# Cross-attention with image tokens on one core: the order of the last three tiles

## The chip, the core and the metric

One Trainium2 chip, one of its cores. The metric is the device time in microseconds (us) of one execution of the program. The engines are TensorE (PE), VectorE (DVE), ScalarE (ACT), GpSimd (POOL) and the DMA queues, here issued by SyncE (SP). They run side by side and wait for each other by semaphores.

## What is computed

Eight batches of 512 rows (`x`, 320 wide) attend to 64 context tokens of width 512; 60 of these are text, 4 are image tokens. There are 20 heads of 16. Shortened from the reference:

```python
q, k_t, v_t = heads(x @ W_q), heads(text @ W_k), heads(text @ W_v)
probs_t = softmax(q @ k_t.T * scale)                       # 60 text tokens
text_out = probs_t @ v_t
k_ip, v_ip = heads(ip @ W_k_ip), heads(ip @ W_v_ip)        # 4 image tokens
qsem = l2norm(probs_t @ text)                              # one vector of 512 a row and head
fused = q @ k_ip.T * scale + 0.5 * (qsem @ l2norm(ip).T)
probs_ip = softmax(fused) * spatial_mask
out = (text_out + probs_ip @ v_ip) @ W_out + b_out + x
```

## The kernel before, in words

The 4096 rows are 32 tiles of 128 rows (t = 0 to 31), four a batch. Each tile has five units of four heads, so there are 160 units (u), and unit u belongs to tile u // 5. For a unit TensorE computes scores into `sc_ps`, VectorE takes maxima, ScalarE the exponents (`e_sb`), TensorE transposes them (`et_ps`, copied by ScalarE) and multiplies them with a table `tab` into `gv_ps`. From `gv_ps` VectorE's `quadratic` (L796) sums up the squared norm of qsem, and ScalarE's `copy_fin` (L636) takes the head outputs, their sums and the semantic scores to `fin`. Every engine runs one loop over `slot(u)`, written out by hand, in which the stages of several units lie beside each other.

When all five units of a tile are done, its own steps follow, which the code calls by the index g of `POST`: tiles 0 to 27 in pairs, tiles 28 to 31 alone. `PLAIN` is 16, the index of tile 30, and `PLAIN + 1` that of tile 31. These steps are:

- `clamp(g)` on VectorE: a guard (L959), a maximum (L962), the reciprocal of the sums `rsum` (L963).
- `normalize(g)` on GpSimd (L523): the text part of `mixed`. It signals `attn_made`.
- `norms(g)` on ScalarE: logarithm (L726) and exponent (L728), which give the inverse norm `rnorm`.
- `fuse` and `centre`: multiply by `rnorm`, add the image scores, take the maximum, subtract it. Up to tile 29 these are GpSimd's L531, L534 and L540 with VectorE's maximum L941 between them. For tiles 30 and 31 VectorE does all four (L969, L972, L974, L976).
- `weights(g)` on ScalarE (L733): the exponent `ipe`.
- `weigh`: sum, reciprocal and product with the mask into `mixed`. Up to tile 28 the product is GpSimd's (L548, L552), for tiles 29 to 31 all is VectorE's (L983, L985, L987). It signals `pip_made`.

Then a tile goes through the out projection. TensorE transposes `mixed` (`attn_transposes`, L1106, which waits for `attn_made` and `pip_made`). ScalarE copies the transpose as its high part (`attn_high`, L641), VectorE subtracts that from the transpose for the low part (`attnT_lows`, L893), TensorE adds up nine products (`out_project`, L1128: high by high, high by low, low by high, over three blocks of rows), VectorE adds the residual (`add_residual`, L900) and SyncE stores the tile (L374). TensorE takes these tasks from the table `MISC`, one a slot: `("at", 0, t)` are the transposes of tile t and `("o", 0, t)` its products, the first five in that slot and the other four in the next. Their results go in turn to the two banks of `mi_ps` (`misc_bank`), and a task waits until the task two before it in the same bank has been read (`bank_released`). With ALL_UNITS = 160 and HALF_UNITS = 10 the end of the table is: transposes of tile 28 in slot 155, its products in 157; tile 29's in 158 and 160; tile 30's in 159 and 162.

Tile 31 has its own code: `last_attn_transposes` (L1135) for two blocks, and `last_products` (L1143 to L1150), which transposes the third block late (L1145), with the copies L746 and L748 on ScalarE and the low part L1008 on VectorE. Its last product (L1150) is taken in full precision and needs no low part. TensorE's order at the end is: slots 160, 161, 162, `last_attn_transposes`, slot 163, `last_products`. VectorE's is: `centre(30)` after slot 158, `weigh(30)` after slot 159, slot 160, then `clamp(31)`, low parts of tile 30, `centre(31)`, `weigh(31)`, low part of tile 31, residuals of tiles 29, 30 and 31 (tiles' numbers stand here for g).

Semaphores count up and each engine's order is fixed, so an instruction that waits holds up all that stands behind it on its engine.

## Time and profile before

| what | us |
|---|---|
| median of 3 runs | 313.21 |
| range of the runs | 312.33 to 313.55 |
| the profiled execution | 312.51 |
| its span, first to last instruction | 310.7 |
| TensorE busy | 300.6 (97%) |
| VectorE busy | 270.9 (87%) |
| ScalarE busy | 273.1 (88%) |
| GpSimd busy | 211.7 (68%) |

A row of a timeline has the start and the length in us, the engine, the line of the kernel, the operation, what it writes and reads, the shapes and the count of instructions merged in it; in brackets is the idle time of the engine in front of it and the instruction that ended it. Instructions of one engine overlap a little at their ends. Several tensors share one place in memory and appear by the name of the place (`place_ctxT`, `place_wq`, `place_w`). A row of the chain has start, length, engine, what is written, line and count.

### The profile page before, as it was taken

To read this page: it belongs to the slowest core of one execution; us is meant where nothing else is said; L and a number is where in the kernel's file an instruction comes from. 1 tells how busy PE (TensorE), PEld (TensorE's weight loads), DVE (VectorE), ACT (ScalarE), POOL (GpSimd) and SP (SyncE) were. 2 spreads that over 40 slices of the span, in tenths; PEclk is the share of its full clock that TensorE was granted. 3 is DMA by queue.
4 is the path that set the end of the run, shared out by engine and by line. 5 is a ranking of instruction groups with operands and counts; after the bars stand their busy time and mean duration, and the time that the engine had idled before them with its cause. 6 is when DMAs were issued, how large, how long until landed. Compare 5 with 4: busy or idle time off the path is not lost.

```text
span 310.7 us, 8849 instructions
## 1 busy us (share of the span) xinstructions
PE 300.6 (97%) x2306; PEld 291.4 (94%) x2306; DVE 270.9 (87%) x1867; ACT 273.1 (88%) x1160; POOL 211.7 (68%) x373
## 2 busy tenths in 40 slices
PE   7899999999999999999999999999999999998976
PEld 6897989989999999999999999999999999998964
DVE  7848878888898989998898889888989899998895
ACT  3647789999999999999999999999999999999941
POOL 3055457688977797879787896879777977675200
PEclk9999999999999999999999999999999999999999
DMA  6992000000010212021202020110102120010011
GB/s 216 338 287 55 4 1 13 1 3 21 20 58 25 63 36 63 24 66 32 66 22 66 31 57 34 30 58 26 51 24 63 36 65 23 24 32 22 23 43 65
DMA packets 15129, 17.01 MB, mean 55 GB/s; under 512 B 2592, under 2 KB 14536, under 8 KB 15080
## 3 DMA queue, kind: packets, MB, share of 16 engines
q1 hardware_dynamic: 15040, 16.38, 17.8%
q8 instruction: 20, 0.33, 0.5%
q14 instruction: 29, 0.24, 0.2%
q10 hardware_dynamic: 40, 0.07, 0.1%
HBM read 10.55 MB, written 5.24 MB: 51 GB/s over the span
## 4 chain that ended last, share of the span: by engine, by line
PE 87%; DVE 4%; ACT 4%; DMA 2%; POOL 1%; issue 1%; SPq 1%; POOLq 0%
PE gv_ps L1093 25%; PE mi_ps L1128 13%; PE mi_ps L1052 12%; PE sc_ps L1072 11%; PE et_ps L1080 10%; PE mi_ps L1106 3%; PE mi_ps L1030 2%; ACT e_sb L627 2%; DMA x_nat<-in_x 2%; PE gv_ps L1210 2%; DVE place_ctxT L796 1%; PE gv_ps L1177 1%; PE sc_ps L1189 1%; PE mi_ps L1032 1%; PE mi_ps L1236 1%; PE et_ps L1210 1%
## 5 line engine op out<-in xcount | busy, mean ns | idle before, releaser
L627 ACT ACTIVATE e_sb<-sc_ps,negmax 128x60 f32<-128x60 f32 x640 | 152.3, 352 | 5.0 <-DVE negmax L788 3.7
L796 DVE CUSTOM_DVE_ANT_0 place_ctxT<-gv_ps,e_sb 128x60 f32<-128x60 f32 x640 | 100.9, 214 | 16.9 <-PE gv_ps L1093 15.3
L1093 PE MATMUL gv_ps<-tab,place_w 128*128 128x160 f32 x640 | 113.3, 299 | 0.1
L1093 PEld LDWEIGHTS gv_ps<-tab,place_w 128*128 128x128 f32 x640 | 94.0, 189 | 1.6 <-ACT place_w L645 0.7
L1072 PE MATMUL sc_ps<-km,qs 128*128 128x256 f32 x320 | 76.8, 321 | 0.0
L645 ACT COPY place_w<-et_ps 128x256 f32<-128x256 f32 x160 | 68.4, 428 | 0.3
L788 DVE TENSOR_REDUCE negmax<-sc_ps 128x4 f32<-128x240 f32 x160 | 63.6, 397 | 0.0
L1080 PE MATMUL et_ps<-ident,e_sb 128*128 128x128 f32 x320 | 61.7, 274 | 1.7 <-ACT e_sb L627 1.3
L796 DVE DVE_READ_ACCUMULATOR2_ANT quad<- 128x1 f32 x640 | 53.0, 83 | 0.0
L636 ACT COPY fin<-gv_ps 128x80 f32<-128x80 f32 x160 | 43.7, 273 | 7.1 <-DVE quad L796 5.9
L1072 PEld LDWEIGHTS sc_ps<-km,qs 128*128 128x128 f32 x320 | 48.2, 191 | 0.2 <-issue 0.2
L423 POOL TENSOR_TENSOR km<-ktok,group_mask 128x512 fp32r<-128x512 f32 x40 | 41.3, 1040 | 9.6 <-DVE ktok L852 6.1
L503 POOL TENSOR_TENSOR qs<-q_full,qs 64x256 fp32r<-64x256 f32 x60 | 43.8, 730 | 4.8
L1080 PEld LDWEIGHTS et_ps<-ident,e_sb 128*128 128x128 f32 x320 | 42.2, 141 | 4.1 <-ACT e_sb L627 3.5
L501 POOL CAST qs<-q_full 64x256 fp32r<-64x256 f32 x60 | 23.6, 393 | 24.9 <-ACT q_full L605 22.9
L523 POOL TENSOR_TENSOR mixed<-fin,place_ctxT 128x640 f32<-128x640 f32 (+1 forms) x18 | 21.6, 1202 | 15.4 <-DVE place_ctxT L963 9.7
L787 DVE COPY sip<-sc_ps 128x12 f32<-128x12 f32 x160 | 26.2, 164 | 1.0 <-PE sc_ps L1072 0.5
L1128 PE MATMUL mi_ps<-wo_parts,attnT 128*128 128x320 f32 x120 | 22.8, 312 | 0.0
L900 DVE TENSOR_TENSOR place_w<-mi_ps,x_nat 128x320 f32<-128x320 f32 x31 | 14.9, 484 | 5.3 <-PE mi_ps L1128 5.3
L1128 PE MATMUL mi_ps<-wo_parts,attnT_low 128*128 128x320 f32 x60 | 19.1, 323 | 0.0
L1052 PE MATMUL mi_ps<-xl,wq_hi 128*128 128x256 f32 (+1 forms) x96 | 19.0, 279 | 0.0
L436 POOL COPY tab<-g_sb 60x315 f32<-60x315 f32 x32 | 14.2, 444 | 6.5 <-POOL tab L436 2.8
(180 smaller groups left out, 557.5 us busy)
## 6 DMA issues: line engine op xcount, KB each, us to landing
x_nat<-in_x SPq DMA_DIRECT2D x16, 320.0 KB, 3.2
out<-place_w SPq DMA_DIRECT2D x32, 160.0 KB, 1.8
place_ctx<-in_ctx SPq DMA_DIRECT2D x4, 256.0 KB, 3.9
place_w<-in_L_xattn_W_v SPq DMA_DIRECT2D x1, 640.0 KB, 7.7
place_w<-in_L_xattn_W_k SPq DMA_DIRECT2D x1, 640.0 KB, 9.6
place_w<-in_L_xattn_W_k_ip SPq DMA_DIRECT2D x1, 640.0 KB, 9.5
place_w<-in_L_xattn_W_v_ip SPq DMA_DIRECT2D x1, 640.0 KB, 11.1
place_ctxT<-in_L_xattn_W_out SPq DMA_DIRECT2D x1, 640.0 KB
```

The lines of the kernel that those rows point to most:

```text
L423: g.tensor_tensor(km[:, b % 2, c].rearrange("p s (j t) -> p s j t", t=TOK), ktok[:, :, c, TOK * b:TOK * b + TOK].unsqueeze(2).to_broadcast ...
L503: g.tensor_tensor(qs[other, half % 2, c, :], q_full[own, m, :], qs[own, half % 2, c, :].bitcast(F32), ALU.subtract).then_inc(q_part, 1)
L627: last = nc.scalar.activation(e_sb[:, slot, TOK * j:TOK * j + T], sc_ps[:, bank, TOK * j:TOK * j + T], ACT.Exp, bias=negmax[:, slot, j:j + 1])
L636: nc.scalar.copy(fin[:, t % TILES, GROUP * c:GROUP * c + GROUP, :], ps[:, :, T:TABW]).then_inc(fin_copied, 1)
L645: nc.scalar.copy(eT[:, u % TRING, :], et_ps[:, u % 2, 0:2 * P]).then_inc(eT_copied, 1)
L788: v.tensor_reduce(negmax[:, u % ERING, :], ps[:, :, 0:T], AX_X, ALU.max, negate=True).then_inc(max_done, 1)
L796: last = v.tensor_tensor_reduce(out=junk[:, u % 2, j, 0:T], in0=gv_ps[:, u % 2, TABW * j:TABW * j + T], in1=e_sb[:, u % ERING, TOK * j:TOK ...
L1052: last = mm(to, w, xx, start=n == 0, stop=n == len(steps) - 1)
L1072: last = mm(sc_ps[:, u % 2, 0:GROUP * TOK], q, km[:, parity, c, part, :], start=part == 0, stop=part == 1)
L1080: last = tr(et_ps[:, u % 2, P * r:P * r + P], e_sb[:, u % ERING, P * r:P * r + P], ident[:])
L1093: last = mm(gv_ps[:, u % 2, 2 * TABW * r:2 * TABW * r + 2 * TABW], eT[:, u % TRING, P * r:P * r + P], tab[:, b % 2, h:h + 2, :].rearrange( ...
L1128: last = mm(ps, steps[n][0], steps[n][1], start=n == 0, stop=n == len(steps) - 1)
```

## The change

Four things change, all behind unit 156.

In `MISC` the products of tile 29 move from slot 160 to 159 and the transposes of tile 30 from slot 159 to 160, so the products stand in front of the transposes. The products of tile 30 now go to a bank of their own, `BANKS[3]` (`out_bank`).

Tile 30's multiplication, addition, subtraction and weight product go to GpSimd (`fuse`, `centre`, `weigh`, then `normalize` of tile 31 behind them). VectorE keeps tile 30's maximum (after slot 159) and its sum and reciprocal, which now stand behind the first two steps of `clamp(31)`.

The reciprocal of `clamp` becomes a function of its own, `sum_reciprocal`. VectorE's order from `clamp(31)` on: sum and reciprocal for tile 30, `sum_reciprocal(31)`, `centre(31)`, residual of tile 29, `weigh(31)`, low parts of tile 30, low part of tile 31, residuals of 30 and 31. On ScalarE tile 30's exponent moves from behind slot 159 to behind slot 160, and `norms(31)` in front of `attn_high(30)`.

On TensorE the ten products with high parts of tiles 30 and 31 come first, then the transpose of tile 31's third block, the three low ones of tile 30, the two low ones and the last one of tile 31.

```diff
@@ -286,7 +286,7 @@
             MISC[at], MISC[at + 2] = ("at", 0, t), ("o", 0, t)
             at += 5 if t + 2 < SINGLE else 3
             MISC[at], MISC[at + 2] = ("at", 0, t + 1), ("o", 0, t + 1)
-        for t, at, after in zip(range(SINGLE, ALL_TILES - 1), (5, 8, 9), (2, 2, 3)):
+        for t, at, after in zip(range(SINGLE, ALL_TILES - 1), (5, 8, 10), (2, 1, 2)):
             MISC[ALL_UNITS - HALF_UNITS + at], MISC[ALL_UNITS - HALF_UNITS + at + after] = ("at", 0, t), ("o", 0, t)
 
         U_AT, U_PARTS = (1, 2, 4, 6, 9), (0, 2, 4, 1, 3)
@@ -303,6 +303,12 @@
         def misc_bank(task):
 
             return MISC_ORDER.index(task) % 2
+
+        def out_bank(t):
+
+            if t == ALL_TILES - 2:
+                return BANKS[3][:, 0:C]
+            return mi_ps[:, misc_bank(("o", 0, t)), 0:C]
 
         def attn_parts(t):
 
@@ -548,7 +554,7 @@
                 nc.gpsimd.tensor_tensor(ipw[:, tiles], iprec[:, tiles],
                                         mask_sb[:, t % TILES:t % TILES + n].unsqueeze(2).to_broadcast([P, n, HEADS]),
                                         ALU.mult).then_inc(ipw_made, 1)
-                pool.wait_ge(ipw_made, g + 1)
+                pool.wait_ge(ipw_made, min(g + 1, PLAIN))
                 nc.gpsimd.tensor_tensor(
                     mixed[:, tiles, C:C + IPCOLS].rearrange("p t (h n) -> p t h n", n=NDIF), ipe[:, tiles, :, 0:NDIF],
                     ipw[:, tiles].unsqueeze(3).to_broadcast([P, n, HEADS, NDIF]), ALU.mult).then_inc(pip_made, 1)
@@ -580,6 +586,9 @@
                 fuse(g)
                 centre(g)
             normalize(PLAIN)
+            fuse(PLAIN)
+            centre(PLAIN)
+            weigh(PLAIN)
             normalize(PLAIN + 1)
 
 
@@ -736,10 +745,10 @@
                 slot(u)
                 if u == ALL_UNITS - 2:
                     norms(PLAIN)
-                if u == ALL_UNITS - 1:
+                if u == ALL_UNITS:
                     weights(PLAIN)
+            norms(PLAIN + 1)
             attn_high(ALL_TILES - 2)
-            norms(PLAIN + 1)
             weights(PLAIN + 1)
 
             act.wait_ge(last_done, 1)
@@ -960,19 +969,22 @@
                                        op0=ALU.mult, op1=ALU.mult).then_inc(guard_made, 1)
                 dve.wait_ge(guard_made, g + 1)
                 v.tensor_tensor(quadc[:, ring(g)], quad[:, ring(g)], guard[:, ring(g)], ALU.max).then_inc(quadc_made, 1)
-                v.reciprocal(rsum[:, ring(g)], ssum).then_inc(rsum_made, 1)
+
+            def sum_reciprocal(g):
+
+                v.reciprocal(rsum[:, ring(g)], fin[:, ring(g), :, FINW - 1]).then_inc(rsum_made, 1)
 
             def centre(g):
 
-                tiles, steps = ring(g), 3 * (g - PLAIN)
+                tiles = ring(g)
                 dve.wait_ge(rnorm_made, g + 1)
                 v.tensor_tensor(semn[:, tiles], fin[:, tiles, :, 0:NDIF],
                                 rnorm[:, tiles].unsqueeze(3).to_broadcast([P, 1, HEADS, NDIF]), ALU.mult).then_inc(end_step, 1)
-                dve.wait_ge(end_step, steps + 1)
+                dve.wait_ge(end_step, 1)
                 v.tensor_tensor(fused[:, tiles, :, 0:NDIF], semn[:, tiles], sip[:, tiles], ALU.add).then_inc(end_step, 1)
-                dve.wait_ge(end_step, steps + 2)
+                dve.wait_ge(end_step, 2)
                 v.tensor_reduce(ipmax[:, tiles], fused[:, tiles], AX_X, ALU.max).then_inc(end_step, 1)
-                dve.wait_ge(end_step, steps + 3)
+                dve.wait_ge(end_step, 3)
                 v.tensor_tensor(ipd[:, tiles], fused[:, tiles], ipmax[:, tiles].unsqueeze(3).to_broadcast([P, 1, HEADS, NIP]),
                                 ALU.subtract).then_inc(ipd_made, 1)
 
@@ -995,20 +1007,25 @@
                     weigh(PLAIN - 1)
                 if u == ALL_UNITS - 3:
                     clamp(PLAIN)
-                if u == ALL_UNITS - 2:
-                    centre(PLAIN)
+                    sum_reciprocal(PLAIN)
                 if u == ALL_UNITS - 1:
-                    weigh(PLAIN)
+                    dve.wait_ge(fused_made, PLAIN + 1)
+                    v.tensor_reduce(ipmax[:, ring(PLAIN)], fused[:, ring(PLAIN)], AX_X, ALU.max).then_inc(ipmax_made, 1)
 
             clamp(PLAIN + 1)
+            dve.wait_ge(ipe_made, PLAIN + 1)
+            v.tensor_reduce(ipsum[:, ring(PLAIN)], ipe[:, ring(PLAIN)], AX_X, ALU.add).then_inc(ipsum_made, 1)
+            dve.wait_ge(ipsum_made, PLAIN + 1)
+            v.reciprocal(iprec[:, ring(PLAIN)], ipsum[:, ring(PLAIN)]).then_inc(iprec_made, 1)
+            sum_reciprocal(PLAIN + 1)
+            centre(PLAIN + 1)
+            add_residual(out_bank(ALL_TILES - 3), ALL_TILES - 3)
+            weigh(PLAIN + 1)
             attnT_lows(ALL_TILES - 2)
-            centre(PLAIN + 1)
-            weigh(PLAIN + 1)
             dve.wait_ge(last_hi, 1)
             v.tensor_tensor(last_attnT_low[:, 0:2 * P], LAST_ATTN[:, 0:2 * P], last_attnT[:, 0:2 * P].bitcast(F32),
                             ALU.subtract).then_inc(last_lo, 1)
-            for t in (ALL_TILES - 3, ALL_TILES - 2):
-                add_residual(mi_ps[:, misc_bank(("o", 0, t)), 0:C], t)
+            add_residual(out_bank(ALL_TILES - 2), ALL_TILES - 2)
             add_residual(LAST_OUT, ALL_TILES - 1)
 
 
@@ -1117,11 +1134,11 @@
 
             def out_project(t, part):
 
-                ps = mi_ps[:, misc_bank(("o", 0, t)), 0:C]
+                ps = out_bank(t)
                 if part == 0:
                     pe.wait_ge(attnT_lo, t + 1)
                     before = bank_released(("o", 0, t))
-                    if before:
+                    if before and t < ALL_TILES - 2:
                         pe.wait_ge(*before)
                 steps = out_steps(t // TILES, *attn_parts(t))
                 for n in (range(5) if part == 0 else range(5, len(steps))):
@@ -1134,21 +1151,6 @@
                 for c in range(2):
                     last = tr(LAST_ATTN[:, P * c:P * c + P], mixed[:, (ALL_TILES - 1) % ARING, P * c:P * c + P], ident[:])
                 last.then_inc(last_done, 1)
-
-            def last_products():
-
-                steps = out_steps(B - 1, last_attnT, last_attnT_low)
-                pe.wait_ge(last_hi, 1)
-                for k in range(4):
-                    mm(LAST_OUT, steps[k][0], steps[k][1], start=k == 0, stop=False)
-                pe.wait_ge(pip_made, len(POST))
-                tr(LAST_IP, mixed[:, (ALL_TILES - 1) % ARING, 2 * P:3 * P], ident[:]).then_inc(last_done, 1)
-                pe.wait_ge(last_lo, 1)
-                for k in range(4, 6):
-                    mm(LAST_OUT, steps[k][0], steps[k][1], start=False, stop=False)
-                pe.wait_ge(last_hi, 2)
-                mm(LAST_OUT, last_ip[0:OUT_ROWS], u_nat[0:OUT_ROWS, B - 1], start=False, stop=True).then_inc(out_done, 1)
-
 
             def idle_products(n):
 
@@ -1301,11 +1303,29 @@
                 if not early and u < ALL_UNITS:
                     table_products(u)
 
-            for u in range(ALL_UNITS + 3):
+            for u in range(ALL_UNITS + 2):
                 slot(u)
             last_attn_transposes()
-            slot(ALL_UNITS + 3)
-            last_products()
+
+            t = ALL_TILES - 2
+            steps, last_steps = out_steps(B - 1, *attn_parts(t)), out_steps(B - 1, last_attnT, last_attnT_low)
+            pe.wait_ge(attnT_hi, t + 1)
+            for n, k in enumerate((0, 1, 2, 3, 6, 7)):
+                mm(out_bank(t), *steps[k], start=n == 0, stop=False)
+            pe.wait_ge(last_hi, 1)
+            for k in range(4):
+                mm(LAST_OUT, *last_steps[k], start=k == 0, stop=False)
+            pe.wait_ge(pip_made, len(POST))
+            tr(LAST_IP, mixed[:, (ALL_TILES - 1) % ARING, 2 * P:3 * P], ident[:]).then_inc(last_done, 1)
+            pe.wait_ge(attnT_lo, t + 1)
+            for n, k in enumerate((4, 5, 8)):
+                last = mm(out_bank(t), *steps[k], start=False, stop=n == 2)
+            last.then_inc(out_done, 1)
+            pe.wait_ge(last_lo, 1)
+            for k in range(4, 6):
+                mm(LAST_OUT, *last_steps[k], start=False, stop=False)
+            pe.wait_ge(last_hi, 2)
+            mm(LAST_OUT, last_ip[0:OUT_ROWS], u_nat[0:OUT_ROWS, B - 1], start=False, stop=True).then_inc(out_done, 1)
 
 
 # ---- launch: one core; inputs and output as the reference has them ----
```

## Rows read from the trace of the kernel before

**Rows 1.** The page: span, and TensorE's granted clock in 40 slices.
```profile
span 310.7 us, 8849 instructions
...
PEclk9999999999999999999999999999999999999999
```

**Rows 2.** The chain that ended last: start us, length us, work.
```profile
302.60 1.32 PE mi_ps L1128 x9
...
306.61 0.12 PE sc_ps L1145
...
307.29 0.61 PE et_ps L1150 x2
...
307.93 0.49 DVE place_w L900
```

**Rows 3.** TensorE's timeline: start us, length us, instruction, idle time before.
```profile
298.33 0.70 PE L1093 MATMUL gv_ps<-tab,place_w 128*128 128x160 f32 x4
...
299.19 0.71 PE L1093 MATMUL gv_ps<-tab,place_w 128*128 128x160 f32 x4
302.08 0.52 PE L1106 MATMUL mi_ps<-ident,mixed 128*128 128x128 f32 x3 [2.18 <-DVE mixed L987]
```

**Rows 4.** VectorE's timeline of the end.
```profile
298.48 0.50 DVE L969 TENSOR_TENSOR place_wq<-fin,place_ctxT 128x60 f32<-128x60 f32 x1
...
299.54 0.24 DVE L976 TENSOR_TENSOR place_wq<-place_wq,place_ctxT 128x80 f32<-128x80 f32 x1
299.70 0.48 DVE L900 TENSOR_TENSOR place_w<-mi_ps,x_nat 128x320 f32<-128x320 f32 x1
...
300.65 0.55 DVE L893 TENSOR_TENSOR attnT_low<-mi_ps,attnT 128x384 fp32r<-128x384 f32 x1
...
301.89 0.21 DVE L796 CUSTOM_DVE_ANT_0 place_ctxT<-gv_ps,e_sb 128x60 f32<-128x60 f32 x1
...
302.83 0.19 DVE L959 SCALAR_TENSOR_TENSOR place_ctxT<-fin 128x20 f32<-128x20 f32 x1 [0.29 <-ACT fin L636]
...
303.78 0.56 DVE L969 TENSOR_TENSOR place_wq<-fin,place_ctxT 128x60 f32<-128x60 f32 x1
...
305.48 0.24 DVE L983 TENSOR_REDUCE place_ctxT<-place_ctxT 128x20 f32<-128x80 f32 x1 [0.34 <-ACT place_ctxT L733]
...
306.06 0.28 DVE L987 SCALAR_TENSOR_TENSOR mixed<-place_ctxT,mask_sb 128x60 f32<-128x60 f32 x1
306.26 0.42 DVE L1008 TENSOR_TENSOR xl<-sc_ps,xh 128x256 fp32r<-128x256 f32 x1
```

**Rows 5.** GpSimd's timeline, steps of tiles 28, 29, 30 and 31.
```profile
289.01 0.22 POOL L548 TENSOR_TENSOR ipw<-place_ctxT,mask_sb 128x20 f32<-128x20 f32 x1
289.31 0.29 POOL L552 TENSOR_TENSOR mixed<-place_ctxT,ipw 128x60 f32<-128x60 f32 x1
291.06 0.30 POOL L531 TENSOR_TENSOR place_wq<-fin,place_ctxT 128x60 f32<-128x60 f32 x1 [1.46 <-ACT place_ctxT L711]
291.43 0.31 POOL L534 TENSOR_TENSOR place_wq<-place_wq,sip 128x60 f32<-128x60 f32 x1
292.71 0.33 POOL L540 TENSOR_TENSOR place_wq<-place_wq,place_ctxT 128x80 f32<-128x80 f32 x1 [0.97 <-DVE place_ctxT L941]
298.14 0.76 POOL L523 TENSOR_TENSOR mixed<-fin,place_ctxT 128x320 f32<-128x320 f32 x1 [5.10 <-DVE place_ctxT L963]
303.50 0.76 POOL L523 TENSOR_TENSOR mixed<-fin,place_ctxT 128x320 f32<-128x320 f32 x1 [4.60 <-DVE place_ctxT L963]
```

**Rows 6.** ScalarE's timeline of the end.
```profile
299.39 0.48 ACT L641 CAST attnT<-mi_ps 128x384 fp32r<-128x384 f32 x1 [0.57 <-PE mi_ps L1106]
...
302.57 0.23 ACT L636 COPY fin<-gv_ps 128x80 f32<-128x80 f32 x1 [1.57 <-DVE quad L796]
...
305.17 0.27 ACT L733 ACTIVATE place_ctxT<-place_wq 128x80 f32<-128x80 f32 x1 [1.43 <-DVE place_wq L976]
305.35 0.35 ACT L746 CAST xh<-sc_ps 128x256 fp32r<-128x256 f32 x1
```

## The prediction

> **What bounds the kernel now.** Read first the page's span and clock [rows 1]: the span is 310.7 us, and TensorE was granted full speed (2.4 GHz) in all 40 slices, so nothing below is a matter of its clock. The profiled execution took 312.51 us, 1.8 us of it outside the span, and the median of the three runs is 313.21 us, 0.7 us above it; the runs themselves lie 1.2 us apart. The sum below is made against 312.51 us and the difference is then carried to the median. Over the whole kernel TensorE sets the pace, but the diff touches only tiles 29 to 31, after unit 156, so only the last 12 us of the span can move.
>
> Read next the chain that ended last [rows 2]. From 302.08 us to 307.90 us it is TensorE without a break worth naming: tile 30's transposes, nine out products of tile 29 (1.32 us, so 0.147 us each), then tile 30's and tile 31's. Only 0.49 us of VectorE and, up to 310.7 us, the last store follow it. Then TensorE's own timeline [rows 3]: in front of those transposes it stood idle for 2.18 us, and what ended that was tile 30's last step on VectorE (`weigh`). Tile 29's products stand behind the transposes in TensorE's order and waited with them. Last, VectorE's timeline [rows 4]: from the end of unit 157's `quadratic` (298.57 us) on it is never idle until 302.5 us. It spends 298.57 to 299.78 us on tile 30's `centre`, then tile 28's residual, unit 158, tile 29's low parts, tile 30's `weigh`, and only at 301.89 us unit 159, whose products had been done since 299.9 us [rows 3]. So both the gap on TensorE and the late last unit come from one queue, VectorE's.
>
> **The change part by part.** (a) Tile 30's `centre` leaves VectorE, and with it four instructions, 298.57 to 299.70 us on its queue. Coming back is one maximum, the shape of L983 (0.24 us). GpSimd takes the multiplication, the addition, the subtraction and the two weight steps: 0.30, 0.31, 0.33, 0.22 and 0.29 us by the same instructions for tiles 28 and 29 [rows 5], with about 0.07 us between dependent ones and 0.08 us for a hand-over from VectorE. GpSimd is free for it: its one instruction here, `normalize` (0.76 us), runs from 298.14 to 298.90 us [rows 5], and on either side it waits about 5 us. So the fused scores are there at 298.90 + 0.30 + 0.07 + 0.31 = 299.55 us (a little overlap taken off).
>
> VectorE now goes: residual of tile 28 from 298.57 to 299.05 us (0.48 us); unit 158, whose products end at 299.03 us [rows 3], to 299.68 us (four instructions of 0.14 us net and the tail); tile 29's low parts, which must wait for ScalarE's copy that ends at 299.39 + 0.48 = 299.87 us [rows 6], from 299.90 to 300.45 us; the maximum to 300.61 us; unit 159 to 301.17 us. GpSimd subtracts from 300.69 to 301.02 us, ScalarE takes the exponent (0.27 us) to 301.32 us and then unit 159's copy (0.23 us) to 301.50 us. It ended at 302.80 us before [rows 6]. **The last unit is 1.3 us earlier.**
>
> (b) Tile 29's products go in front of tile 30's transposes and into the gap: low parts at 300.45 us, nine products, done at about 302.05 us. That takes 1.32 us out of the stretch behind the transposes. They move past nothing else on TensorE, and the bank they write needs tile 28's residual, done at 299.05 us.
>
> (c) Tile 30's transposes do not become earlier, they become later. The sum and reciprocal of `weigh` now stand on VectorE behind `clamp(31)`, which waits for the copy of unit 159. From 301.50 us: guard and maximum to 301.94 us (0.44 us, an estimate from L959's 0.19 us [rows 4], two such steps and a hand-over), sum and reciprocal to 302.39 us (0.58 us from L983 to L987 [rows 4], less the overlap), and GpSimd's two weight steps with their hand-over 0.08 + 0.22 + 0.07 + 0.29 to 303.06 us. The transposes start at about 303.15 us, against 302.08 us [rows 3]. Queued behind them are everything of tiles 30 and 31 on TensorE. Without any other wait TensorE would end at 307.90 + 1.07 - 1.32 = 307.65 us; the gain of (b) is nearly eaten.
>
> (d) Tile 31's `normalize` stands behind these steps on GpSimd: 303.03 to 303.80 us, against 304.26 us before. Tile 31's first two transposes follow to 304.25 us (an estimate of 0.38 us from the 0.52 us of three [rows 3]), in the shadow of ScalarE's copy of tile 30's transposes (303.70 to 304.20 us, 0.49 us).
>
> (e) TensorE then has ten products of high parts in a row, 1.47 us from 304.25 us: 305.72 us. They need tile 31's high parts, which ScalarE has after its exponent for tile 31 (0.27 us) and the copy (0.35 us) [rows 6], at 304.70 us. Then one transpose (0.12 us [rows 2]), three low products (0.44 us), two (0.29 us) and the last, unsplit one (0.61 us [rows 2]): 307.18 us.
>
> Can VectorE keep up? Its `centre(31)` starts at about 302.5 us (303.78 us before), and here is the cost that the numbers of rows 4 hide. The first step of `centre` took 0.50 and 0.56 us, where one of 80 elements with the same two operands in SBUF (L976) took 0.24 us. Both times it ended 0.08 us after the end of GpSimd's `normalize` (298.98 beside 298.90, 304.34 beside 304.26) [rows 4, 5]. So a VectorE instruction that reads two operands from SBUF waits for the GpSimd instruction beside it. In the changed kernel all of `weigh(30)` and `normalize(31)` run beside `centre(31)`: its first step ends at about 302.77 us, its second with the weight step at 303.13 us, the maximum (untouched) at 303.39 us, the subtraction at 303.95 us, behind `normalize`. Unhindered the four would end at 303.5 us. Both values come to the same, because ScalarE has the transposes' copy in front of the exponent until 304.20 us: exponent to 304.42 us, then sum, reciprocal and product as before (from the exponent's end at 305.44 us to 306.34 us, 0.90 us [rows 4, 6]) to 305.32 us, tile 30's low parts to 305.75 us, tile 31's to 306.08 us. The first is needed at 305.84 us and the second at 306.28 us. Tile 29's residual (0.48 us) lies in front of this, in the wait for the exponent. TensorE is last, by 0.1 to 0.2 us. The Trainium skill, page "SBUF — State Buffer", section "Who interferes with whom", says that a VectorE instruction with two SBUF inputs contends with a GpSimd instruction that reads SBUF, and that whoever comes first keeps the shared pair for its whole instruction. The trace agrees for VectorE as the loser; for GpSimd as the loser no row shows a price, and that side of the rule is the third rival.
>
> (f) Nothing is added at the end: residual of tile 31 from 307.21 us instead of 307.93 us [rows 2], tile 30's residual before it in the 0.6 us that the last products take, and the store as before, 2.28 us from the residual's end (308.42 us) to the end of the span.
>
> The sum: 307.93 - 307.21 = 0.72 us less. 312.51 - 0.72 = 311.8 us for such an execution, and 313.21 - 0.72 = **312.5 us** for the median. About 0.5% (1.57 us) is what a measurement of this kernel can tell from no change; the forecast lies well inside.
>
> **The rivals.** First, GpSimd holds VectorE off over two instructions in a row, since it starts the next before VectorE gets its turn: `centre`'s second step ends after `normalize`, at 303.9 us, the fourth at 304.43 us, the exponent at 304.73 us, tile 29's residual at 304.83 us, `weigh` at 305.7 us, tile 31's low parts at 306.45 us, and the end is 0.45 us earlier than before rather than 0.72 us: 312.8 us. For it: GpSimd's records follow each other at 0.07 us or less. Against: the 0.50 us step got in at once.
>
> Second, the whole wait of 2.18 us goes: 311.0 us. For it speaks that the waiting products of tile 29 are gone from behind it. Against it speaks (c): the releaser of the transposes moves from 301.98 to 303.06 us.
>
> Third, slower than before: the hand-overs on GpSimd. Everything of tile 30 now hangs on its two weight steps, and ScalarE's exponent for tile 31 stands behind the copy that waits for them. If VectorE's `centre` takes the port first and each of GpSimd's steps waits for it (0.2 to 0.3 us each, the time of the VectorE step), the weights come at 303.8 us instead of 303.06 us, the exponent at 305.2 us, `weigh(31)` at 306.1 us, the low parts of 30 and of 31 behind it at 306.95 us, and TensorE ends at 306.95 + 1.22 = 308.2 us (1.22 us from the end of L1008 at 306.68 us [rows 4] to 307.90 us): 0.3 us slower, 313.5 us. It decides from the point where `weigh(31)` ends after 305.86 us, because tile 30's low parts (0.42 us) now stand between it and tile 31's. That is 0.54 us behind the forecast.
>
> Fourth, the change does not do what it says: ScalarE's and GpSimd's hand-overs are long enough that VectorE waits for the fused scores or the exponent as long as it worked on them before. Then the end stays where it is, 313.2 us. For it: seven hand-overs between engines where there were three. Against: every wait of VectorE up to unit 159 is placed above behind work that ends later anyway, the fused scores (299.55 us) by 0.9 us.
>
> **How the numbers follow.** Forecast 0.58; first rival 0.20; second 0.06; third 0.12; fourth 0.04. The low end is the gain if VectorE and TensorE both go through without a wait, 1.02 us (`weigh(31)` at 305.32 instead of 306.34 us), with 0.4 us of scatter of a median of such runs: 311.8 us. The high end is the third rival: 313.5 us. Only the second rival (0.05 of its 0.06) would be faster by over 0.5%; slower by over 0.5% needs the third at five times its price: 0.02. The rest, 0.93, is within 0.5%.
>
> **What would show it.** In the profile after: unit 159's `fin` copy ending at 301.5 us; tile 29's products at 300.5 us, before the transposes; tile 30's transposes later than before, at about 303.15 us, released by GpSimd and not by VectorE; `centre(31)` on VectorE stretched beside `normalize(31)`; ten products in a row from about 304.25 us; residual of tile 31 at about 307.2 us. The prediction is wrong if the transposes start before 302.5 us, if the ten products start after 305 us, or if VectorE waits for GpSimd before unit 159.

## The result and the profile after

The changed kernel takes 311.88 us (median of 13 executions, 311.56 to 312.81 us) against 313.09 us before (13 executions, 312.13 to 313.55 us). The ratio is 0.9968 with a 95% interval of 0.9957 to 0.9978: some 1.0 us faster, or 0.3% (the two medians lie 1.21 us apart). That is less than the 0.5% that the prediction counted as visible, but the interval doesn't reach 1. The forecast was 0.72 us less, 312.5 us, in a range of 311.8 to 313.5 us.

The profiled execution took 311.56 us, with a span of 309.7 us. In it unit 159's table products start at 298.63 us, before at 299.19 us [rows 3]. This 0.56 us arose in the first 28 us, where both kernels have the same code and wait for their loads; from the first exponent (33.15 us before, 32.60 us after) to unit 159 both take 266.03 us within 0.01 us. To compare the ends, 0.56 us is added to the times of after below. The measure of the end is called S here and in all runs: from the start of unit 159's table products to the start of tile 31's residual. Before it is 307.93 - 299.19 = 8.74 us, after 306.89 - 298.63 = 8.26 us. So the profiled ends differ by 0.48 us only, while the times differ by 1.0 us; the profiled pair makes up the rest with its starts, and whether the other executions do so too is the first question of the experiments.

TensorE's timeline of after (start us, length us, line and operation, in brackets the idle time):

```profile
298.63 0.71 PE L1110 MATMUL gv_ps<-tab,place_w 128*128 128x160 f32 x4
299.95 0.85 PE L1145 MATMUL mi_ps<-wo_parts,attnT 128*128 128x320 f32 x4 [0.61 <-DVE attnT_low L902]
...
302.64 0.52 PE L1123 MATMUL mi_ps<-ident,mixed 128*128 128x128 f32 x3 [1.09 <-issue]
303.30 0.44 PE L1152 MATMUL sc_ps<-ident,mixed 128*128 128x128 f32 x2
303.72 0.85 PE L1314 MATMUL et_ps<-wo_parts,xh 128*128 128x320 f32 x4
304.42 0.46 PE L1314 MATMUL et_ps<-u_all,xh 128*128 128x320 f32 x2
304.71 0.75 PE L1317 MATMUL et_ps<-wo_parts,xh 128*128 128x320 f32 x4
305.30 0.27 PE L1319 MATMUL sc_ps<-ident,mixed 128*128 128x128 f32 x1
```

The wait of 2.18 us [rows 3] has become two, 0.61 us in front of tile 29's products and 1.09 us in front of tile 30's transposes (L1123). VectorE's and GpSimd's timelines of the same stretch:

```profile
301.84 0.22 DVE L981 TENSOR_TENSOR place_wq<-fin,place_ctxT 128x60 f32<-128x60 f32 x1
302.09 0.22 DVE L984 TENSOR_TENSOR place_wq<-place_wq,sip 128x60 f32<-128x60 f32 x1
302.35 0.24 DVE L986 TENSOR_REDUCE place_ctxT<-place_wq 128x20 f32<-128x80 f32 x1
302.62 0.72 DVE L988 TENSOR_TENSOR place_wq<-place_wq,place_ctxT 128x80 f32<-128x80 f32 x1
...
306.89 0.49 DVE L909 TENSOR_TENSOR place_w<-et_ps,x_nat 128x320 f32<-128x320 f32 x1 [0.35 <-PE et_ps L1328]
```

```profile
301.94 0.22 POOL L554 TENSOR_TENSOR ipw<-place_ctxT,mask_sb 128x20 f32<-128x20 f32 x1 [1.50 <-DVE place_ctxT L1019]
302.24 0.29 POOL L558 TENSOR_TENSOR mixed<-place_ctxT,ipw 128x60 f32<-128x60 f32 x1
302.50 0.75 POOL L529 TENSOR_TENSOR mixed<-fin,place_ctxT 128x320 f32<-128x320 f32 x1
```

Of the four steps of `centre(31)` only the last is stretched, 0.72 us instead of the 0.24 us of L976 [rows 4]: it started 0.12 us after GpSimd's `normalize(31)` and ended 0.09 us after it.

The chain that ended last in after (start us, length us, engine, what is written, line) now runs through this GpSimd work:

```profile
301.49 0.29 DVE place_ctxT L1019
...
301.94 0.22 POOL ipw L554
...
302.54 0.72 POOL mixed L529
303.26 0.04 issue
303.30 0.44 PE sc_ps L1152 x2
303.74 1.13 PE et_ps L1314 x6
304.88 0.59 PE et_ps L1317 x4
305.46 0.11 PE sc_ps L1319
```

### The profile page after: what moved, and what is told of

Its sections match the earlier page's. It is cut to its first block, busy times and chain, and to the rows that moved or that the text cites. A ratio compares the mean times of both kernels' runs of the same rounds, so it can differ in the third digit from the quotient of the medians.

```text
span 309.7 us, 8850 instructions
## 1 busy us (share of the span) xinstructions
PE 300.8 (97%) x2306; PEld 291.5 (94%) x2306; DVE 270.0 (87%) x1863; ACT 272.9 (88%) x1160; POOL 212.7 (69%) x378
## 4 chain that ended last, share of the span: by engine, by line
PE 86%; ACT 5%; DVE 4%; POOL 2%; DMA 1%; issue 1%; SPq 0%; POOLq 0%; DVEq 0%
PE gv_ps L1110 25%; PE mi_ps L1069 12%; PE mi_ps L1145 12%; PE sc_ps L1089 11%; PE et_ps L1097 10%; ACT e_sb L636 3%; PE mi_ps L1123 3%; PE mi_ps L1047 2%; PE gv_ps L1212 2%; DMA place_ctx<-in_ctx 1%; PE gv_ps L1179 1%; PE sc_ps L1191 1%; PE mi_ps L1238 1%; PE mi_ps L1049 1%; DVE place_ctxT L805 1%; PE et_ps L1212 1%
## 5 line engine op out<-in xcount | busy, mean ns | idle before, releaser
L805 DVE DVE_READ_ACCUMULATOR2_ANT quad<- 128x1 f32 x640 | 52.2, 82 | 0.0
L1145 PEld LDWEIGHTS mi_ps<-wo_parts,attnT 128*128 128x128 f32 x120 | 18.0, 188 | 1.1 <-DVE attnT_low L902 1.1
```

The costliest lines, as they stand in the source:

```text
L805: last = v.tensor_tensor_reduce(out=junk[:, u % 2, j, 0:T], in0=gv_ps[:, u % 2, TABW * j:TABW * j + T], in1=e_sb[:, u % ERING, TOK * j:TOK ...
L1145: last = mm(ps, steps[n][0], steps[n][1], start=n == 0, stop=n == len(steps) - 1)
```

## The experiments

The theory after the comparison was: the end is 0.48 us shorter as worked out, by the three parts together, and the rest of the gain is either scatter of the start or something that one profile doesn't show. The rivals were that one part alone is the gain, or that the changed program starts faster. Every run is timed against the kernel before on the same chip, and each execution has its mean granted clock beside its time.

### The two kernels again

No edit in either.

> The kernel before, unchanged, as a control. The stretch S, from the start of unit 159's table products to the start of tile 31's residual, is 8.74 us in the trace of before (299.19 to 307.93 us). Theory: S is 8.74 us again within 0.1 us, the ratio is 1.000 within 0.002, and what the two first traces show ahead of unit 156 (0.57 us) is scatter of the start that comes and goes. Rival: the start is the same in every execution of one program; then this kernel's unit 159 products start at 299.2 us again.

> The changed kernel again. In its first trace S is 8.26 us (298.63 to 306.89 us), 0.48 us less than before, while the time fell by about 1.0 us. Theory: S is 8.26 us again, unit 159's products start anywhere within 298.6 to 299.6 us, and the ratio over these runs is 0.9975 to 0.9985 (0.5 to 0.8 us). Rival: the program of the changed kernel also starts faster, by some 0.5 us each time; then the ratio is 0.9968 again and unit 159's products start at 298.6 us again.

The kernel before against itself: ratio 0.9997 (0.9986 to 1.0008), median 312.71 us. The changed kernel: 0.9972 (0.9961 to 0.9983), median 311.94 us, S 8.26 us again, and unit 159's products now at 299.36 us. So the start is scatter, and the gain is 0.9 us again all the same, more than the theory's 0.5 to 0.8 us. The answer was in the control's trace, whose S is 9.81 us, not 8.74 us. Its stretches of 1 us (busy us of each engine with its count; PEclk, the third number from the end of a row, is the granted clock) and the timeline of TensorE with the last residual:

```profile
core 0: us, PE busy (x) PEld busy (x) DVE busy (x) ACT busy (x) POOL busy (x), PEclk, DMA share, GB/s
...
301.00:302.00 1.00, 0.13 (x1) 0.16 (x2) 0.93 (x8) 0.00 (x0) 0.00 (x0) 1.00 0.31 109
302.00:303.00 1.00, 1.00 (x8) 1.00 (x8) 0.67 (x9) 0.61 (x2) 0.00 (x0) 0.87 0.00 0
303.00:304.00 1.00, 1.00 (x6) 1.00 (x5) 1.00 (x4) 0.44 (x2) 0.70 (x1) 0.50 0.00 0
304.00:305.00 1.00, 1.00 (x5) 1.00 (x5) 0.82 (x4) 0.04 (x1) 0.05 (x1) 0.50 0.06 16
305.00:306.00 1.00, 1.00 (x6) 0.96 (x6) 0.67 (x3) 0.23 (x1) 0.00 (x0) 0.50 0.00 0
306.00:307.00 1.00, 1.00 (x7) 0.91 (x7) 0.52 (x3) 0.37 (x1) 0.00 (x0) 0.93 0.00 0
```

```profile
298.98 0.71 PE L1093 MATMUL gv_ps<-tab,place_w 128*128 128x160 f32 x4
...
301.87 0.52 PE L1106 MATMUL mi_ps<-ident,mixed 128*128 128x128 f32 x3 [2.18 <-DVE mixed L987]
302.14 0.93 PE L1128 MATMUL mi_ps<-wo_parts,attnT 128*128 128x320 f32 x4
302.87 0.74 PE L1128 MATMUL mi_ps<-wo_parts,attnT_low 128*128 128x320 f32 x2
...
304.20 1.27 PE L1128 MATMUL mi_ps<-wo_parts,xh 128*128 128x320 f32 x4
...
308.79 0.49 DVE L900 TENSOR_TENSOR place_w<-et_ps,x_nat 128x320 f32<-128x320 f32 x1 [0.96 <-PE et_ps L1150]
```

After the same wait of 2.18 us TensorE's clock fell to half (0.50 of 2.4 GHz, that is 1.2 GHz) from about 302.7 to 306.1 us, and a product that adds 0.147 us at full clock added 0.27 us. The first profile happened to show an execution without this [rows 1]. The mean clock tells the two kinds apart: 0.998 to 1.0 without the fall, 0.994 or 0.995 with it. (A mean of 0.999 can come from behind the last product, where nothing is lost: in the trace of after the clock falls at about 308.8 us, 1.9 us after TensorE's last work.) Only the profiled executions show where the fall lies; for the others it is read from the mean. Over all executions of the kernel before in these studies (the control and the ones that ran beside the experiments) 42 were at full clock, mean 312.50 us, and 60 had the fall, mean 313.21 us. Of the changed kernel's 25 executions 22 were at full clock, mean 311.92 us, and 3 had the fall, mean 312.78 us; none of these 3 was profiled.

### The wait of before, filled

```diff
                 if kind == "at":
+                    if index == ALL_TILES - 2:
+                        for _ in range(16):
+                            tr(BANKS[0][:, 0:P], ident[:], ident[:])
                     attn_transposes(index)
```

> The kernel before with 16 transposes of the identity (about 0.11 us each, 1.8 us) put into TensorE's wait of 2.18 us, into a bank that nobody reads any more; nothing else differs. In the control two kinds of executions stood side by side: 7 of 12 at full clock (mean 312.46 us) and 5 with a mean clock of 0.995 (313.22 us), whose trace shows TensorE at half speed from 302.9 to 306.1 us, after the wait. Theory: the idle time is what brings the drop; filled, every execution has clock 1.0, S stays 8.74 us, the median is 312.45 us and the ratio 0.999. Rival: the drop comes of the executions, not of the idle time; then about half of them are at 0.995 again.

Measured: 12 of 12 executions at full clock, S 8.74 us, median 312.34 us, ratio 0.9977 (0.9966 to 0.9988). Work that computes nothing made the kernel before 0.7 us faster, where 0.999 was expected, about 0.3 us. Beside it 21 of 35 executions of the kernel before had the fall and took 0.70 us longer, so the clock is worth 0.42 us of the 0.68 us between the means. The other quarter of a microsecond has no cause on record: S is the same, and the filled kernel's mean of 312.31 us lies 0.19 us below the 312.50 us of the kernel before at full clock. Differences of this size between the means of two programs are not readings of their ends. TensorE's timeline:

```profile
299.58 1.91 PE L1298 MATMUL sc_ps<-ident 128*128 128x128 f32 x16
301.92 0.52 PE L1106 MATMUL mi_ps<-ident,mixed 128*128 128x128 f32 x3 [0.43 <-issue]
302.20 0.83 PE L1128 MATMUL mi_ps<-wo_parts,attnT 128*128 128x320 f32 x4
```

Nothing else of the end moved, so the idle time is what brings the fall. Idle time alone doesn't settle it, since with it 42 of 102 executions kept the full clock.

### Only tile 29's products in front

```diff
-        ... (5, 8, 9), (2, 2, 3)):
+        ... (5, 8, 10), (2, 1, 2)):
```

with `out_bank` for tile 30's products; all else as before.

> Only tile 29's products in front of tile 30's transposes (with tile 30's products in a bank of their own); VectorE keeps all of tile 30's steps. Theory: the products fill the wait (301.25 to 302.6 us on the scale of before), the transposes start 0.6 us later than before and their low part is ready at 304.0 us, which is when TensorE got to them before: S is 8.7 us within 0.1 us, no gain. Rival: the moved 1.32 us of products are the gain by themselves; then S is about 7.5 to 8.2 us.

Measured: S 8.99 us, ratio 0.9990 (0.9979 to 1.0001), and 11 of 11 executions at full clock, mean 312.55 us, so at full clock no gain (before 312.50 us). The theory's "no gain" holds, but S missed its 8.7 us within 0.1 us. As it said, the products run at 301.31 us and the transposes start at 302.73 us, 0.6 us later than before. But VectorE was done with tile 30's low parts only at 304.33 us (expected 304.0 us), and TensorE then waited 1.16 us for them, a new wait in the place of the old. What this part brings is that a wait of 2.18 us becomes two, of 1.35 and 1.16 us, behind which none of the 11 executions lost its clock.

```profile
301.31 0.85 PE L1134 MATMUL mi_ps<-wo_parts,attnT 128*128 128x320 f32 x4 [1.35 <-DVE attnT_low L899]
...
304.38 0.86 PE L1134 MATMUL et_ps<-wo_parts,xh 128*128 128x320 f32 x4 [1.16 <-DVE u_all L899]
```

### Only the GpSimd part

Against the changed kernel the table, the bank and TensorE's last order are those of before. VectorE's order has to differ too, since tile 29's products now come late:

```diff
             centre(PLAIN + 1)
-            add_residual(out_bank(ALL_TILES - 3), ALL_TILES - 3)
-            weigh(PLAIN + 1)
             attnT_lows(ALL_TILES - 2)
+            weigh(PLAIN + 1)
...
+            add_residual(out_bank(ALL_TILES - 3), ALL_TILES - 3)
             add_residual(out_bank(ALL_TILES - 2), ALL_TILES - 2)
```

> Only tile 30's steps on GpSimd and VectorE's and ScalarE's new orders; on TensorE tile 29's products stay behind tile 30's transposes and the products of tiles 30 and 31 keep their order. Theory: unit 159's copy is 1.3 us earlier, but the transposes come 1.0 us later and the 1.3 us of tile 29's products behind them: S is 9.0 us (0.25 us more than before), ratio 1.001. Rival: relieving VectorE is the gain by itself; then S is about 8.3 us.

Measured: slower, ratio 1.0049 (1.0033 to 1.0065), S 10.97 us, and all 6 executions with the fall, behind a wait of 3.30 us. Neither number of S was near. To part the order's cost from the clock's, the same kernel with 26 such transposes in the wait:

> The kernel with only the GpSimd part, whose wait of 3.30 us on TensorE (clock drop in all 6 executions, S 10.97 us) is filled with 26 transposes of the identity. Theory: what it lost against the kernel before (about 1.9 us against executions at full clock) is partly the clock: without the idle time no execution drops, S is 9.5 to 9.9 us and the time 313.3 us. Rival: the order alone costs it; then S stays at 10.9 us though the clock is 1.0.

Measured: 10 of 10 at full clock, S 9.60 us, ratio 1.000 (0.9987 to 1.0013), mean 313.07 us. So the clock cost 1.37 us of S, and the order 0.86 us against before (9.60 - 8.74), not the 0.25 us that were expected. The chain of this trace shows where:

```profile
302.99 0.46 issue
303.45 0.52 PE mi_ps L1121 x3
303.97 2.23 PE mi_ps L1143 x14
306.20 0.22 PE sc_ps L1150 x2
306.42 0.58 PE mi_ps L1143 x4
307.00 0.73 PE et_ps L1158 x4
307.73 0.12 PE sc_ps L1160
```

Tile 30's transposes (L1121) start 1.12 us later than before, counted from the start of unit 159's products (4.01 against 2.89 us), and behind them TensorE works without a wait up to tile 31's third block. From the transposes to tile 31's residual it takes 5.59 us, before 5.85 us. So the relief of VectorE can give back only the 0.26 us that TensorE had spent in small waits, and 1.12 - 0.26 = 0.86 us. VectorE itself has time to spare here: it waits 1.01 us for ScalarE in front of tile 31's low part, and that is not on the chain.

### Only the high parts first, and both orders of TensorE without GpSimd

The first is the kernel before with `out_bank` and the changed kernel's last block on TensorE, the second has the new table as well. Neither has the GpSimd part.

> The kernel before with only TensorE's last order changed: six products of tile 30 and four of tile 31 with high parts ahead of the low ones (tile 30's in a bank of their own). The wait of 2.18 us stays. Theory: tile 31's high parts come only at 305.7 us behind ScalarE's exponent, so the order gains 0.1 us at most: S 8.6 to 8.75 us at full clock, 312.4 us in such executions, and about half of the executions have the clock drop. Rival: this order is the gain; then S is 8.3 us.

> The changed kernel without its GpSimd part: tile 29's products in front and the high parts first, VectorE keeps all steps of tile 30 (products in front alone gave S 8.99 us and no clock drop in 11 executions). Theory: everything of tile 31 still comes 1 us later on VectorE than in the changed kernel: S 8.5 us, 312.2 us at full clock, no drops or few. Rival: the two orders on TensorE are all of it; then S is 8.26 us as in the changed kernel.

Measured for the first: S 8.84 us, 6 executions at full clock with a mean of 312.43 us and 6 with the fall at 312.71 us; ratio 0.9985 (0.9974 to 0.9997). For the second: S 8.90 us, 12 of 12 at full clock, mean 312.45 us, ratio 0.9989 (0.9977 to 1.0001). Both S lie above what was expected (8.6 to 8.75 us and 8.5 us), and at full clock neither gains anything that can be told from the 0.2 us of scatter between programs. In both, tile 31's high products wait for ScalarE until 305.5 us, as VectorE gets to tile 31 as late as before; the second one's row:

```profile
305.49 0.86 PE L1306 MATMUL et_ps<-wo_parts,xh 128*128 128x320 f32 x4 [0.20 <-ACT xh L752]
```

So no part alone shortens the end, and the two orders of TensorE together don't either. The GpSimd part with only one of these orders was not run.

### Who gets the port

GpSimd's `normalize(31)` computed twice, the first time into a place that nobody reads:

```diff
             weigh(PLAIN)
+            pool.wait_ge(rsum_made, PLAIN + 2)
+            nc.gpsimd.tensor_tensor(
+                e_sb[:].rearrange("p r t -> p (r t)")[:, 0:C].rearrange("p (h d) -> p h d", d=D),
+                fin[:, (ALL_TILES - 1) % TILES, :, NDIF:NDIF + D],
+                rsum[:, (ALL_TILES - 1) % TILES].unsqueeze(2).to_broadcast([P, HEADS, D]), ALU.mult).then_inc(consts_step, 1)
             normalize(PLAIN + 1)
```

> The changed kernel with the product of normalize(31) computed twice on GpSimd (0.75 us), the first time into a place nobody reads, with no wait between the two. In the changed kernel the last step of centre(31) started 0.12 us into normalize(31) and ended 0.09 us after it (0.72 us long instead of 0.24 us). Theory: GpSimd keeps the port over instructions that follow each other without a wait, so this step now ends 0.1 us after the second: 1.45 us long; S 9.0 us or more. Rival: VectorE gets its turn between two GpSimd instructions; then the step is 0.72 us long again and the second product is delayed; S 9.0 us as well, from tile 31's transposes.

VectorE's, then GpSimd's timeline:

```profile
302.69 0.73 DVE L993 TENSOR_TENSOR place_wq<-place_wq,place_ctxT 128x80 f32<-128x80 f32 x1
```

```profile
302.56 0.75 POOL L593 TENSOR_TENSOR e_sb<-fin,place_ctxT 128x320 f32<-128x320 f32 x1
303.27 0.75 POOL L529 TENSOR_TENSOR mixed<-fin,place_ctxT 128x320 f32<-128x320 f32 x1
```

The step is 0.73 us long as before and ends 0.11 us after the first of the two, while the second, right behind it, is neither visibly longer nor late. The theory falls, in the one execution that there is: the waiting VectorE instruction was not held over two GpSimd instructions, and the prediction's first rival falls with it. S can't be compared with either expectation: it is 10.26 us, with the clock's fall in it (0.50 from about 304.8 to 308.2 us), behind waits of 0.62, 1.11 and 0.86 us.

### Tile 30's sum and reciprocal in front of clamp(31)

```diff
-            clamp(PLAIN + 1)
             dve.wait_ge(ipe_made, PLAIN + 1)
             v.tensor_reduce(ipsum[:, ring(PLAIN)], ...
             dve.wait_ge(ipsum_made, PLAIN + 1)
             v.reciprocal(iprec[:, ring(PLAIN)], ...
+            clamp(PLAIN + 1)
```

> The changed kernel with one move on VectorE: tile 30's sum and reciprocal stand in front of clamp(31) instead of inside it, where VectorE waited 0.30 us for unit 159's copy with tile 30's exponent already there. Theory: the chain runs through these two steps, GpSimd's weight steps, normalize(31) and tile 31's first transposes; GpSimd starts 0.5 us earlier, tile 30's transposes too, S is 7.75 us (0.5 us less than 8.26 us), 311.4 us at full clock, ratio 0.995 to 0.9965. Rival: VectorE's centre(31), delayed by 0.35 us, becomes what tile 31 waits for; then S is 8.2 us or more.

Measured: S 8.37 us, 0.11 us more than the changed kernel, mean 311.86 us (12 of 12 at full clock), ratio 0.9969 (0.9958 to 0.9980). The expected 0.5 us did not come, and the rival is right. The transposes did start 0.43 us earlier, but the norm came later, and `centre(31)` now began just behind the start of `normalize(31)` (302.18 to 302.93 us) and stood for nearly all of it:

```profile
302.23 0.78 DVE L981 TENSOR_TENSOR place_wq<-fin,place_ctxT 128x60 f32<-128x60 f32 x1 [0.35 <-ACT place_ctxT L737]
303.04 0.22 DVE L984 TENSOR_TENSOR place_wq<-place_wq,sip 128x60 f32<-128x60 f32 x1
```

In the changed kernel the first three steps were past before `normalize(31)` could take the port, and the fourth waited where ScalarE had other work anyway.

### Tile 30's last product back on VectorE

VectorE's order is tile 30's sum, the guard and maximum of tile 31, both reciprocals, tile 30's product as one instruction of VectorE (`product`), tile 29's residual, `centre(31)`, `weigh(31)`; `weigh(30)` leaves GpSimd.

```diff
-            clamp(PLAIN + 1)
             dve.wait_ge(ipe_made, PLAIN + 1)
             v.tensor_reduce(ipsum[:, ring(PLAIN)], ...
+            clamp(PLAIN + 1)
             dve.wait_ge(ipsum_made, PLAIN + 1)
             v.reciprocal(iprec[:, ring(PLAIN)], ...
             sum_reciprocal(PLAIN + 1)
-            centre(PLAIN + 1)
+            product(PLAIN)
             add_residual(out_bank(ALL_TILES - 3), ALL_TILES - 3)
+            centre(PLAIN + 1)
             weigh(PLAIN + 1)
```

> The changed kernel with tile 30's last product back on VectorE (one instruction, 0.28 us, for GpSimd's two with their hand-over), its sum in front of clamp(31) and its reciprocal behind the guard and the maximum, and tile 29's residual in front of centre(31), where VectorE waits for the norm and for GpSimd's port anyway. Theory: tile 30's transposes start 0.5 us earlier than in the changed kernel, centre(31) waits only for one GpSimd instruction (normalize(31), which starts 0.2 us earlier) and ends no later: S 7.9 us within 0.15 us, 311.6 us at full clock, no clock drops, as TensorE's waits are about 0.6 and 0.6 us. Rival: centre(31) is again held longer, as with the sum in front (0.78 us in its first step); then S is 8.3 us or more.

Measured: S 8.05 us, median 311.41 us, ratio 0.9952 (0.9933 to 0.9970), 6 of 6 at full clock. The gain over the changed kernel is 0.2 us of S, which is the upper edge of the expected 7.9 us within 0.15 us: `centre(31)` waited for one GpSimd instruction only (its first step 0.41 us), but began at 302.67 us behind the residual. TensorE then waited for tile 30's low parts, since VectorE stood idle 0.34 us for tile 31's exponent in front of them. The last run moves them into that wait:

```diff
             centre(PLAIN + 1)
-            weigh(PLAIN + 1)
             attnT_lows(ALL_TILES - 2)
+            weigh(PLAIN + 1)
```

> The last kernel (product on VectorE, S 8.05 us) with tile 30's low parts (0.55 us on VectorE) in front of weigh(31), into the 0.34 us in which VectorE waited for tile 31's exponent. Theory: weigh(31) ends 0.13 us later, but tile 31's low part 0.3 us earlier, and TensorE no longer waits for tile 30's low parts: S 7.75 to 7.85 us, 311.2 us at full clock, ratio to before 0.9945. Rival: TensorE's transpose of tile 31's third block, which waits for weigh(31), holds everything behind it; then S is 8.05 us or more.

Measured: S 7.68 us, median 311.38 us, 5 of 5 at full clock, ratio 0.9945 (0.9931 to 0.9958). The theory holds, with S a little below its 7.75 to 7.85 us. This version is faster than both kernels, by 0.55% against the one before and by about 0.5 us against the changed one (mean 311.40 us against 311.92 us, both at full clock). TensorE's timeline has no wait left behind the tenth product:

```profile
304.69 0.83 PE L1321 MATMUL et_ps<-wo_parts,xh 128*128 128x320 f32 x4
305.36 0.31 PE L1323 MATMUL sc_ps<-ident,mixed 128*128 128x128 f32 x1
305.43 0.54 PE L1326 MATMUL et_ps<-wo_parts,u_all 128*128 128x320 f32 x2
```

## Why the prediction was right, and where it was not

The direction and the mechanism at the end were right, and the time lies in the range, close to its lower end. That it is so close to that end is a matter of a cost that the prediction had ruled out, the clock, and is not to its credit. The steps against the trace of after (with 0.56 us added):

| step | predicted | measured |
|---|---|---|
| (a) unit 159's copy ends | 301.50 | 301.43 |
| (b) tile 29's products start | 300.45 | 300.51 |
| (c) tile 30's transposes start | 303.15 | 303.20 |
| (d) `normalize(31)` | 303.03 to 303.80 | 303.06 to 303.81 |
| (e) `centre(31)` ends | 303.95 | 303.90 |
| (e) `weigh(31)` ends | 305.32 | 305.30 |
| (e) the ten high products | 304.25 to 305.72 | 304.28 to 306.02 |
| residual of tile 31 starts | 307.21 | 307.45 |

**The transposes came later, not earlier**, as (c) had it, and the time still fell: the second rival (the whole wait goes) was out. The runs with one part alone and the run with both orders show that (b) and the new last order need the relief of VectorE, and the filled GpSimd kernel shows that the relief without them is a loss. Its trace and that of after add up to the whole of S: the transposes start 1.12 us later (4.01 us behind unit 159's products in both), the small waits of TensorE behind them are gone (0.26 us), and tile 29's nine products no longer stand there (5.59 us less 1.32 us is 4.27 us; after takes 4.25 us). 1.12 - 0.26 - 1.34 = -0.48 us. By this sum the new last order shortens nothing by itself; whether TensorE would wait again without it was not run.

**One term was too small.** The ten high products were counted at 0.147 us each, a figure from a stretch in which TensorE was already running [rows 2]. Here the first of them waited 0.2 us for ScalarE's copy, and by the chain the six of L1314 took 1.13 us, 0.25 us more than 6 x 0.147 us. Two things make up the 0.25 us. A product in a running stretch adds 0.147 us, but the first behind a wait counts from its start to its end, and a record of one product is 0.31 us long. And this first one is 0.42 us long, not 0.31 us. That is nearly the whole difference between the 0.72 us forecast and the 0.48 us by which the profiled end is shorter.

**The port** behaved as (e) said for the last step of `centre(31)`, but its first two steps were not held by GpSimd's short weight steps: 0.22 us each. They ended 0.15 and 0.26 us before the forecast, 0.10 us of it by an earlier start, and `normalize(31)` held the last step so that the end was the same. GpSimd's 0.22 and 0.29 us instructions were no longer than in rows 5 either, so the third rival, in which GpSimd loses the port again and again, has nothing in this trace for it; the one place where GpSimd was late is the hand-over from VectorE's reciprocal, 0.17 us instead of 0.08 us.

**What failed is a sentence in the first part**: that nothing below was a matter of TensorE's clock. It rested on one execution [rows 1]. The control's trace has half the clock for 3.4 us behind the wait of 2.18 us; 60 of 102 executions of the kernel before have the mean clock of such an execution and are 0.71 us longer on average, and only 3 of 25 executions of the changed kernel have it. The whole gain can be split so: 312.50 - 311.92 = 0.58 us at full clock, and (60/102 - 3/25) x 0.71 = 0.33 us for the clock, 0.91 us together, where the means of all executions differ by 312.92 - 312.02 = 0.90 us. Of the gain at full clock 0.48 us is in S; the other 0.1 us is less than the 0.19 us by which the filled kernel differed with the same S. In the medians the clock counts in full: 313.21 us, from which the forecast started, is the mean of the executions with the fall, 311.88 us lies with those without it, and most executions are of the one kind before and of the other after. So the median came out 0.6 us below the forecast through a cost of the kernel before that its profile did not show. Without the clock's share the forecast of 0.72 us would have been 0.1 to 0.2 us too large.

What stays open is why 3 of 25 executions of the changed kernel still had the fall. The runs give points only (waits of 0.61 and 0.40 us: 0 of 5; 0.62 and 0.42 us: 0 of 6; 0.62 and 0.67 us: 0 of 12; 1.35 and 1.16 us: 0 of 11; 1.35 and 1.14 us: 0 of 12; 0.61 and 1.09 us: 3 of 25; 0.62, 1.11 and 0.86 us: 1 of 1; 2.18 us: 60 of 102; 2.17 and 0.39 us: 6 of 12; 3.30 us: 6 of 6), and they don't fall in order of the longest wait alone.

## What to carry to other kernels

At the end of a kernel, moving work into an engine's wait pays only if what stands behind it is ready when the moved work is done; otherwise a new wait takes the place of the old, as the 1.16 us did with tile 29's products in front alone. Three moves here, each worth nothing or less alone, took 0.48 us off the end together. A wait of TensorE costs more than its length where the clock falls behind it, so compare several executions with their granted clocks before calling a profile typical; if the wait can't be removed, idle transposes in it kept the clock up in 22 of 22 executions. And let VectorE start its steps with two operands in SBUF before a long GpSimd instruction starts, not just after: the same step took 0.22 us in the changed kernel and 0.78 us with the sum in front.

## What the runs showed of the hardware

- In the control's trace TensorE's granted clock fell to 0.50 about 0.9 us after the end of a wait of 2.18 us, and stayed there for 3.4 us. By their mean clock 60 of 102 executions of this one program had such a fall, and were 0.71 us longer on average. Behind a wait of 3.30 us it was 6 of 6. With the waits filled by transposes it was 0 of 12 and 0 of 10. In the kernel with only the high parts first the 6 executions with the fall were 0.28 us longer; no trace of one was taken.
- A VectorE step with two operands in SBUF that started just behind the start of a GpSimd product of 0.75 us ended 0.08 to 0.11 us after it, 0.72 to 0.78 us long instead of 0.22 or 0.24 us. Beside two such products without a wait between them it ended 0.11 us after the first (one execution). GpSimd's steps of 0.22 and 0.29 us beside such VectorE steps were not longer than alone.
- The first product of 128x320 behind a wait of TensorE was 0.41 to 0.42 us long, the following ones 0.31 us, and each of these added 0.147 us.
